# Half of the stage base, the drive and a clamp moved from VectorE to ScalarE and GpSimd, with the weight split respread

### What is the reference?

```python
def derivative(q, p, drive, coupling, bias):
    dq = q - q**3 / 3 - p + drive + tanh(q) @ coupling.T + bias
    dp = EPSILON * (q + ALPHA - BETA * p)
    return dq, dp
# step: dq1..dq4 at q, q + DT/2*dq1, q + DT/2*dq2, q + DT*dq3 (p alike)
q = clip(q + DT/6 * (dq1 + 2*dq2 + 2*dq3 + dq4), -20, 20)
p = clip(p + DT/6 * (dp1 + 2*dp2 + 2*dp3 + dp4), -20, 20)
# on all q's (64 steps x 64 rows = 4096 tokens of 512):
shared = (silu(g) * y) @ shared_dw.T          # y, g = split(q @ shared_gw.T)
w, topk = two largest of sigmoid(q @ gate_w.T) + gate_bias, normalised
out = x + shared + sum over the two experts of w_e * (silu(g_e) * u_e) @ down_w[e].T
```

### Which lines change?

The pieces of the split are spread over the stages more evenly, and PE waits for the shared expert's pieces where it first uses them. At the first stage of a step (but the first of all), tanh reads `base`, the state before its clamp. The drive's scaling goes from DVE to ACT (four instructions, one per column block), and the clamp of `p` from DVE to POOL. At stages `k = 1, 2` ACT makes `-STEP*p/BETA` in a new tile `less`, POOL adds `ref`, and DVE makes `base` from cubic and `less` in one instruction in place of two.

```diff
-AHEAD = 3 * 2 * N
+AHEAD = 3 * 4 * H
-for n in range(NP):
-    g = (2, 2, 3, 3, 4, 4, 4, 5, 5, 5, 6, 6, 6, 7, 7, 7)[n] if n < 16 else GS + n - 16
-    HI_AT.setdefault(g, []).append(n)
-LO_AT = {g + (g >= GS): at for g, at in HI_AT.items()}
+HI_AT = {1: [0], 2: [1], 3: [2], 4: [3], 5: [4, 5], 6: [6], 7: [7, 8], 8: [9, 10], 9: [11], 10: [12], 11: [13]}
+for n in range(2 * PER, NP):
+    HI_AT.setdefault(12 + (n - 2 * PER) * 50 // (NP - 2 * PER), []).append(n)
+LO_AT = {g + 1: at for g, at in HI_AT.items()}
-    g = max(1, PER * e - 3)
+    g = 2 + e * 50 // E
     LOAD_AT[g] = (e, True)
...
-            split_until(eng, max(n - 1, 0))
+            split_until(eng, max(n - 2, 0))
...
                     tt(ref[:], q[0][:], drv[st][:], ALU.add).then_inc(s["ref_rdy"], 1)
+                    if t:
+                        pool.wait_ge(s["psum4"], t)
+                        pool.tensor_scalar(p[0][:], p[1][:], -CLAMP * BETA - ALPHA, CLAMP * BETA - ALPHA, ALU.max,
+                                           ALU.min).then_inc(s["p0_rdy"], 1)
                 p_ready(pool, pos, i)
                 tt(vel[:], q[k][:], p[k][:], ALU.subtract).then_inc(s["v_rdy"], 1)
+                if k in (1, 2):
+                    pool.wait_ge(s["scaled_p"], 2 * t + k)
+                    if k == 2:
+                        pool.wait_ge(s["ref2_rdy"], t + 1)
+                    tt(less[:], ref[:], less[:], ALU.add).then_inc(s["less_rdy"], 1)
                 if k == 2:
                     pool.wait_ge(s["psum1"], t + 1)
-                    pool.wait_ge(s["base_rdy"], g + 1)
...
-                act.wait_ge(s["q_rdy"], g + 1)
-                act.activation(tanh, src[:], ACT.Tanh).then_inc(s["tanh_rdy"], 1)
+                if i % STAGES == 0 and g:
+                    act.wait_ge(s["next_raw"], g // STAGES)
+                    act.activation(tanh, base[:], ACT.Tanh).then_inc(s["tanh_rdy"], 1)
+                else:
+                    act.wait_ge(s["q_rdy"], g + 1)
+                    act.activation(tanh, src[:], ACT.Tanh).then_inc(s["tanh_rdy"], 1)
...
+            def scaled_p(pos, i):
+                k, st = i % STAGES, i // STAGES
+                act.wait_ge(s["p_rdy"], pos.tiles(3 * STEPS, 0, 3 * st + k))
+                if k == 2:
+                    act.wait_ge(s["base_rdy"], pos.tiles(GS, 0, i))
+                act.activation(less[:], p[k][:], ACT.Copy, scale=-STEP[k] / BETA).then_inc(s["scaled_p"], 1)
+            def drive_of(pos, st):
+                act.wait_ge(s[f"drv_in{st}"], pos.tiles(16, 0, 16))
+                for c in range(NC):
+                    last = act.activation(drv[st][:, c], drv[st][:, c], ACT.Identity, scale=DT / 2,
+                                          bias=bias_sb[:, c:c + 1])
+                last.then_inc(s["d_rdy"], 1)
...
                     if chain:
+                        if (i + 1) % STAGES in (1, 2):
+                            scaled_p(pos, i + 1)
                         tanh_of(pos, i + 1)
...
+                        if i == 0:
+                            drive_of(pos, 1)
+                        if i == STAGES and pos.tile < TILES - 1:
+                            drive_of(Pos(pos.tile + 1), 0)
...
+                if k in (1, 2):
+                    dve.wait_ge(s["less_rdy"], 2 * t + k)
+                    dve.wait_ge(s["cubic_rdy"], g + 1)
+                    stt(base[:], cube, -STEP[k], less[:], ALU.mult, ALU.add).then_inc(s["base_rdy"], 1)
...
-                    dve.wait_ge(s["psum4"], t + 1)
-                    dve.tensor_scalar(p[0][:], p[1][:], -CLAMP * BETA - ALPHA, CLAMP * BETA - ALPHA, ALU.max,
-                                      ALU.min).then_inc(s["p0_rdy"], 1)
...
-                    if pos.tile == 0:
-                        for n in LO_AT.get(i, ()):
-                            if not BY_POOL[n]:
-                                piece_lo(dve, n)
...
+                        if pos.tile == 1:
+                            split_until(pe, NC)
                         router(pos)
```

More of the change, by code:

```diff
@@ L73 @@
 BY_POOL = [n % PER >= (NC if n < 2 * PER else PER // 2) for n in range(NP)]
-HI_AT = {}
-for n in range(NP):
-    g = (2, 2, 3, 3, 4, 4, 4, 5, 5, 5, 6, 6, 6, 7, 7, 7)[n] if n < 16 else GS + n - 16
-    HI_AT.setdefault(g, []).append(n)
-LO_AT = {g + (g >= GS): at for g, at in HI_AT.items()}
+HI_AT = {1: [0], 2: [1], 3: [2], 4: [3], 5: [4, 5], 6: [6], 7: [7, 8], 8: [9, 10], 9: [11], 10: [12], 11: [13]}
+for n in range(2 * PER, NP):
+    HI_AT.setdefault(12 + (n - 2 * PER) * 50 // (NP - 2 * PER), []).append(n)
+LO_AT = {g + 1: at for g, at in HI_AT.items()}
 LOAD_AT = {}
 for e in range(E):
-    g = max(1, PER * e - 3)
+    g = 2 + e * 50 // E
     LOAD_AT[g] = (e, True)
@@ L194, in build @@
         vel = sb("vel", [P, NC, B])
+        less = sb("less", [P, NC, B])
         ref = sb("ref", [P, NC, B])
@@ L245, in build @@
                  "tanh_rdy th_rdy tl_rdy sq_rdy rk_mm cubic_rdy base_rdy next_raw q_rdy "
-                 "v_rdy w_rdy p_rdy p0_rdy half_base ref_rdy ref2_rdy z_rdy third_rdy drv_in0 drv_in1 d_rdy "
+                 "v_rdy w_rdy p_rdy p0_rdy scaled_p less_rdy half_base ref_rdy ref2_rdy z_rdy third_rdy drv_in0 drv_in1 d_rdy "
                  "qsum psum1 psum3 psum3a psum4 qh_rdy qp_rdy "
@@ L525, in stage @@
                 if k == 1:
-                    pool.wait_ge(s["half_base"], g + 1)
+                    pool.wait_ge(s["half_base"], 2 * t + 1)
                     pool.wait_ge(s["ref_rdy"], t + 1)
+                    pool.wait_ge(s["less_rdy"], 2 * t + 1)
                     tt(ref[:], ref[:], drv[st][:], ALU.add).then_inc(s["ref2_rdy"], 1)
@@ L602, in tanh_of @@
                 src = q[i % STAGES]
-                act.wait_ge(s["q_rdy"], g + 1)
-                act.activation(tanh, src[:], ACT.Tanh).then_inc(s["tanh_rdy"], 1)
+                if i % STAGES == 0 and g:
[4 more added lines that the diff above has]
+                    act.activation(tanh, src[:], ACT.Tanh).then_inc(s["tanh_rdy"], 1)
                 act.wait_ge(s["tanh_rdy"], g + 1)
                 act.activation(th[:, 0], tanh, ACT.Copy, scale=ST).then_inc(s["th_rdy"], 1)
+                if i % STAGES == 0:
+                    act.wait_ge(s["q_rdy"], g + 1)
                 act.activation(cube, src[:], ACT.Square, scale=3.0 ** -0.5).then_inc(s["sq_rdy"], 1)
@@ L622, in _ @@
                 act.activation(hi, first_buf[n][:, 0:cols], ACT.Copy, scale=SW).then_inc(s["w_hi"], 1)
+            act.wait_ge(s["bias_rdy"], 1)
+            drive_of(Pos(0), 0)
             def gate_of(pos, j):
@@ L668, in tile_part @@
                         piece_hi(act, n)
-                        if pos.tile == 0 and BY_POOL[n]:
-                            piece_scaled(act, n)
                     if chain:
+                        if (i + 1) % STAGES in (1, 2):
+                            scaled_p(pos, i + 1)
                         tanh_of(pos, i + 1)
                         for n in HI_AT.get(pos.tiles(GS, 0, i), ()):
-                            if pos.tile > 0 and BY_POOL[n]:
+                            if BY_POOL[n]:
                                 piece_scaled(act, n)
@@ L722, in _ @@
                 stt(lo, first_buf[n][:, 0:cols], SW, hi, ALU.mult, ALU.subtract).then_inc(s["w_lo"], 1)
[L723 to L732, removed]
             def base_of(pos, i, ffn):
@@ L748, in base_of @@
                     routing(g_route, table[i][0])
[L749 to L752, removed]
-                else:
[L754 to L762, removed]
+                if k in (1, 2):
+                    if route_of(pos.tile):
+                        routing(g_route, table[i][1])
+                    dve.wait_ge(s["less_rdy"], 2 * t + k)
+                    dve.wait_ge(s["cubic_rdy"], g + 1)
+                    stt(base[:], cube, -STEP[k], less[:], ALU.mult, ALU.add).then_inc(s["base_rdy"], 1)
+                else:
+                    if k == 0:
+                        dve.wait_ge(s["ref_rdy"], t + 1)
+                    else:
+                        dve.wait_ge(s["qsum"], 3 * t + 3)
+                    dve.wait_ge(s["cubic_rdy"], g + 1)
+                    stt(cube, cube, -STEP[k], (q[1] if k == 3 else ref)[:], ALU.mult,
+                        ALU.add).then_inc(s["half_base"], 1)
+                    if route_of(pos.tile):
+                        routing(g_route, table[i][1])
+                    p_ready(dve, pos, i)
+                    dve.wait_ge(s["half_base"], 2 * t + 1 + (k == 3))
+                    stt(base[:], p[k][:], -STEP[k] / BETA, cube, ALU.mult, ALU.add).then_inc(s["base_rdy"], 1)
                 if k == 2:
@@ L985, in tile_part @@
                         sums(pos, i)
[L986 to L989, removed]
                     if ffn and i == 1 or experts and i == 5:
                         hidden(pos, i // 2)
[L992 to L995, removed]
+                    for n in LO_AT.get(pos.tiles(GS, 0, i), ()):
+                        if not BY_POOL[n]:
```

(10 more changed lines are left out.)

### What does the profiler show before the change?

How to read it: one execution, slowest core, us unless ns; L and a number is a source line. 1 busy time by engine, 2 the same in 40 slices (tenths; PEclk the granted TensorE clock), 3 DMA queues, 4 the chain that set the end, 5 groups by cost and what they waited for, 6 DMA issues and landing times.

```text
span 1400.8 us, 45974 instructions
## 1 busy us (share of the span) xinstructions
PE 1235.7 (88%) x17700; PEld 885.1 (63%) x17700; DVE 1070.3 (76%) x3018; ACT 638.5 (46%) x1662; POOL 839.7 (60%) x1004
## 2 busy tenths in 40 slices
PE   3577677767999999999999999999999999989996
PEld 3455555555677676767676767676767777645553
DVE  6789898888888897989887888888888889631111
ACT  4665555554444544444444444444544454312221
POOL 4576767666666666665656675766666665541222
PEclk9898999899999999999999999999999999999999
DMA  9122234112433333333434343334333334365554
GB/s 309 61 94 67 99 130 125 41 47 62 78 78 59 81 59 93 60 83 57 84 60 91 62 90 55 93 62 91 64 78 77 78 66 64 79 157 84 84 84 61
DMA packets 172357, 117.19 MB, mean 84 GB/s; under 512 B 136112, under 2 KB 144432, under 8 KB 170864
## 3 DMA queue, kind: packets, MB, share of 16 engines
q1 hardware_dynamic: 156016, 76.16, 23.7%
q0 software_dynamic: 16128, 38.09, 13.6%
HBM read 39.95 MB, written 47.00 MB: 62 GB/s over the span
## 4 chain that ended last, share of the span: by engine, by line
PE 58%; DVE 21%; POOL 7%; issue 6%; ACT 5%; DMA 1%; SPq 0%; POOLq 0%; DVEq 0%; ACTq 0%
PE ps_g L1072 14%; PE ps_u L1072 14%; PE ps_y L1086 10%; PE ps_rk L1048 6%; PE ps_rk L1053 6%; PE ps_rk L1049 6%; POOL expert_rows L540 2%; DVE tanh L756 2%; DVE th L806 2%; ACT tanh L604 2%; DVE q L781 2%; PE ps_t L1079 2%; DVE tanh L743 2%; DVE arena L320 2%; ACT th L606 2%
## 5 line engine op out<-in xcount | busy, mean ns | idle before, releaser
L1048 PE MATMUL ps_rk<-th,cw 128*128 128x64 f16 x4096 | 285.4, 196 | 116.7 <-ACT th L606 105.2
L1048 PEld LDWEIGHTS ps_rk<-th,cw 128*128 128x128 f16 x4096 | 265.3, 100 | 136.2 <-ACT th L606 107.8
L1086 PE MATMUL ps_y<-arena,ht 128*128 (+3 forms) x1224 | 292.6, 385 | 1.7 <-DVE ht L949 1.6
L604 ACT ACTIVATE tanh<-q 128x256 f32<-128x256 f32 x257 | 99.6, 388 | 411.8 <-DVE q L781 273.8
L1049 PE MATMUL ps_rk<-th,cw 128*128 128x64 f16 x4096 | 285.2, 196 | 0.0
L1072 PE MATMUL ps_g<-arena 128*128 x864 | 262.9, 317 | 13.3 <-DMA arena<-expert_rows 6.9
L513 POOL TENSOR_TENSOR vel<-q,p 128x256 f32<-128x256 f32 x256 | 229.2, 895 | 66.1 <-DVE q L781 50.4
L524 POOL TENSOR_TENSOR p<-p,vel 128x256 f32<-128x256 f32 x192 | 143.6, 748 | 202.8 <-DVE base L762 121.3
L1049 PEld LDWEIGHTS ps_rk<-th,cw 128*128 128x128 f16 x4096 | 260.1, 100 | 6.5
L1072 PE MATMUL ps_u<-arena 128*128 x864 | 262.5, 317 | 0.0
L1072 PE MATMUL ps_g<-arena,qp 128*128 128x352 f16 x768 | 235.3, 319 | 0.0
(11 more groups left out here) (137 smaller groups left out, 2284.6 us busy)
## 6 DMA issues: line engine op xcount, KB each, us to landing
arena<-in_up SPq DMA_DIRECT2D x10, 1408.0 KB, 7.9
result<-res SPq DMA_DIRECT2D x33, 256.0 KB, 2.0
drv<-in_drive SPq DMA_DIRECT2D x64, 128.0 KB, 2.2
res<-in_rows SPq DMA_DIRECT2D x32, 256.0 KB, 3.1
arena<-in_down SPq DMA_DIRECT2D x20, 256.0 KB, 6.8
arena<-in_down SPq DMA_DIRECT2D x10, 192.0 KB, 6.9
arena<-expert_rows SPq DMA_TRANSPOSE x72, 4.1
tok<-expert_rows SPq DMA_DIRECT2D x72, 0.5 KB, 1.8
```

The source lines that it names most:

```text
L604: act.activation(tanh, src[:], ACT.Tanh).then_inc(s["tanh_rdy"], 1)
L1048: mm(ps_rk[:, o], lo, th[:, 0, k], start=o == k == 0, stop=False)
L1086: last = mm(ps_y[:], ht[0:hn, a, k], weights(hn, b, UP + k * N, N), start=first and k == 0 and a == b, stop=final and k == len(HK) - 1 and ...
```

### How long did it take before?

| | |
|---|---|
| median of three runs | 1406.14 us |
| profiled execution, its own time | 1402.56 us |
| span of its trace | 1400.8 us |
| PE busy | 1235.7 us (88%) |
| DVE busy | 1070.3 us (76%) |
| POOL busy | 839.7 us (60%) |
| ACT busy | 638.5 us (46%) |
| share of the chain that ended last | PE 58%, DVE 21%, POOL 7%, ACT 5% |
| mean granted TensorE clock | 0.968 of full speed |

### What was predicted before the run?

DVE was taken to set the pace in tiles 1 to 7 and PE from tile 8 on. Gains of 15, 8 and 8 us took 1406 to 1375; 3 us given back to a lagging POOL made 1378, range 1355 to 1402.

### What happened to the run time?

Slower: a run takes 6.7% more time than it did.

The changed kernel took 1496.87 us, the median of four runs (1492.88 to 1497.23), beside 1404.21 us for the kernel before: 1.067 times as long, with a 95% interval of 1.062 to 1.071. The profiled execution took 1492.88 us, its span is 1491.1 us, and the mean granted TensorE clock 0.936 (before 0.968).

A forecast was written before the change was run, and what follows sets the result against it.

The forecast's parts named there:

- That PE is the limit from tile 8 on, and DVE before it: Tiles 1 to 7: in-order DVE sets the pace, busy 32.9 of 36 us; from tile 8 on PE is busy 97%.
- It becomes nearly as full as DVE, so of the 4.5 us I count half: Tiles 1 to 7: POOL gains some 5 us of work per tile, so 2.2 us saved in each, 15 us.
- Tile 0 gains 8 us: Tile 0: more than half of its 16 split pieces leave, part return in tile 1; saves 8 us.
- Early tanh gains 8 us: From tile 8 on: tanh from the unclamped state takes a short DVE pass out of each step's end wait; some 8 us.
- The rival, with ACT's scaled p ahead of tanh and POOL late, at 1425 us: Scaled p waits for POOL, delaying tanh half a microsecond twice a tile over 32 tiles; 1425 us; chance of slower 0.14.

### Why was the prediction wrong?

The main cause of the 93 us is the addition that builds half of the base on POOL, together with the clamp of p on POOL. With them POOL ran up to five instructions back to back, and a DVE instruction with all its operands in SBUF often stood until the last of them ended. Two instructions of the routing (r_lo, the first of the scoring, and r_zt, the first behind the ranks) took 2.7 and 3.1 us on average in place of 0.5 and 0.6, with the base of the next state behind them; the sum of p took 1.1 in place of 0.5 us, with `hid`, the experts' hidden values, behind it. Without that addition and ACT's scaling for it, and with POOL's wait for the base at the third stage back, the kernel took 1407.73 us; with everything, 1496.87.

The addition fills the gap in which POOL used to wait for ACT between vel and p, and the change also took away POOL's wait for the base at the third stage. From 400 to 1000 us POOL stood idle ahead of the sum of p for 101.8 us before, 60.5 of them in that wait for the base; after, for 38.2 us. Every kernel that was run with the addition also lacks that wait, so what each of the two costs was not separated. The longer sum of p alone is not the 93 us either: it took 1.08 us also with the addition alone in the kernel before, which cost some 20 us and left the two routing instructions at 0.5 us.

The Trainium skill, page "SBUF — State Buffer", section "Who interferes with whom", says that VectorE and GpSimd share a pair of ports under an exclusive lock, which a VectorE instruction needs if it has two SBUF inputs or runs in a two-port mode, as `tensor_scalar` can. By that rule the trace agrees: r_zt has two SBUF inputs, r_lo is a `tensor_scalar` in SBUF, and the cubic product, which reads one input from PSUM, kept its 0.42 us (mean of 120, 0.43 at most), though 84 of the 120 ran beside a computing instruction of POOL. The page has the loser blocked for the whole instruction of the winner; here r_zt was blocked through up to five of them, and the measurement decides.

Point by point:

- **That PE is the limit from tile 8 on, and DVE before it**: so it was in the kernel before. After the change PE waited 49.7 us in 600 for `hid` (4.9 before), and its own work grew by 38 us in all, with the mean granted clock at 0.936 in place of 0.968. From tile 8 on a pair of tiles (an even and an odd one) took 80.5 us in place of 73.9, which over 12 pairs is 80 of the 90 us between the two traces.
- **"It becomes nearly as full as DVE, so of the 4.5 us I count half"** (4.5 us of work taken from DVE in each tile, worth 15 us over tiles 1 to 7): this is the step that failed. It treated POOL's time as POOL's own, a matter of how full it is. POOL was only 66% busy; what counted was where its instructions stood, since they held up DVE. Nothing of the 15 us came: even without the addition, tiles 1 to 7 took 280.8 us where they had taken 272.4 (by the start of the last clamp of q in tiles 0 and 7).
- **Tile 0 gains 8 us**, by losing more than half of its 16 split pieces: seven hi and nine lo halves of the 16 left it, and it gained 10 (its last clamp of q began at 45.6 us in place of 55.6). It was given back: tile 7 ended 10.8 us later than before with the whole change, and 1.3 us earlier without the addition. How much of that is the pieces of the split that moved into later tiles was not measured by itself.
- **Early tanh gains 8 us**: the wait that it was to shorten did shrink, from 13.4 to 9.4 us in 600 without the addition, but the wait for `hid` rose there from 4.9 to 14.2, and the time was 0.5% above before.
- **The rival, with ACT's scaled p ahead of tanh and POOL late, at 1425 us**: it named the right instructions and the right direction, with a mechanism that is second, and its number does not follow from its terms (half a microsecond twice a tile over 32 tiles is 32 us, which on 1378 gives 1410). Tanh did start late (DVE waited 65.4 us in 600 for its second half, 23.3 before), but when one wait was added so that POOL paused after the addition, that wait stayed at 64.1 us and the kernel still got 54 us faster, 1442.65 us.

That the clamp matters is shown: put back on DVE alone it brought 1422.05 us, the addition alone in the kernel before took 1421.05, and all but the addition 1407.73. Without the other each leaves the kernel at most some 20 us slower; together they cost 93. The two by themselves, without the new split, the drive and the early tanh, were not run; with the drive back on DVE the kernel stayed at 1488.29 us.

How the clamp acts is not shown. Its 1.07 us at the first stage of a step make p later, with it the scaled p and the tanh behind it. But DVE's routing work does not fall later against POOL's train by it: r_lo began 1.36 us after POOL's vel in the changed kernel and 1.52 us after it with the clamp back on DVE, r_zt 0.45 and 0.53 us in most tiles. With the clamp back the train at that stage had no gap in 24 of 32 cases, yet the two took only 1.2 and 0.8 us on average; the wait for the tanh half fell to 36.9 us. What a stand costs, and how little decides on it, the changed kernel's own trace shows. These are POOL's vel and DVE's r_zt at the second stage of tile 9, then of tile 11; both times POOL ran vel, less, p, ref and drv without a gap:

```profile
380.77 1.32 POOL L517 TENSOR_TENSOR vel<-q,p 128x256 f32<-128x256 f32 x1
381.28 0.24 DVE L922 TENSOR_TENSOR r_zt<-r_o,r_lo 128x16 f32<-128x16 f32 x1
...
457.84 1.24 POOL L517 TENSOR_TENSOR vel<-q,p 128x256 f32<-128x256 f32 x1
458.37 3.46 DVE L922 TENSOR_TENSOR r_zt<-r_o,r_lo 128x16 f32<-128x16 f32 x1
```

Both times r_zt began some 0.5 us after vel. In tile 9 it took 0.24 us and the stage, from one new `q` to the next, 5.28 us; in tile 11 it stood to the end of the train, and the stage took 7.62 us. From tile 9 on it stood like this in 10 of the 12 odd tiles. When DVE gets in and when it stands was not settled. Nor was it separated what part of the some 40 us that were left with the added wait is late tanh, what is the missing wait at the third stage, and what is other stretches.

### What carries over to other kernels?

Work that moves from VectorE to GpSimd need not be off VectorE's path while VectorE has instructions that run from SBUF to SBUF: look at the gaps between GpSimd's instructions, since an added one brought back 54 us here, and look for a small VectorE instruction whose mean time has grown several times over. When a stretched instruction is moved and the next one stretches instead, look for the cause in the other engine's train and not in the place of the victim. Two moves that cost little each can cost much together, so a bundle is taken apart by leaving one out as well as by putting one in.

### What was not expected of the hardware?

- A VectorE instruction could stand through several GpSimd instructions that followed each other without a gap: r_zt, 128x16 elements, took up to 3.58 us, through the rest of one and four whole ones (0.19 us when it was moved out of the train), and in tile 3 the sum of p took 5.08 us. It was not always so: with the clamp back on VectorE, r_lo took 0.5 us in 7 of 11 even tiles and 1.9 or 2.6 us in the others, each time beside GpSimd instructions without a gap.
- The clamp, a `tensor_scalar` on 128x256 float32, took 1.07 us on GpSimd against 0.70 us on VectorE, though an addition with two inputs (the sum into p) took only 0.74 us on GpSimd in the same stretch.
- An added wait on GpSimd made the kernel 54 us faster, 3.6% of 1497 us.
